# Two 16-dim softmax cores reordered, two residual steps moved into the stages behind them, loads by batch

### Which function is being tuned?

```python
x = layernorm(x + attn(x))            # 16 heads of 16, softmax over 256 keys, then @ w_proj + b_proj
x = layernorm(x + cross(x, ctx))      # 16 heads of 64
x = layernorm(x + moe(x))
x = layernorm(x + rwkv(x))
x = layernorm(x + window(x, ctx, ctx))  # 16 heads of 16, band of 128, no projection
x = layernorm(x + experts(x))         # 8 dense experts, gated
# attn, per batch and head:
p = softmax(scale * q @ k.T); out = p @ v
```

### What was edited?

- Core: the values of a quad, and ScalarE's copy of them, come behind the transposed scores and exponentials of the next pair. q and k lie in four slots of one batch each and are loaded three batches ahead; v is loaded unpadded (256 columns) in both cores and spread by GpSimd; the constants are loaded first.
- qkv stores the parts by batch in two halves, and v unpadded.
- post0 is gone: cross attention loads the self core's output and x by batch, projects, adds, normalises and turns them inside its loop over pairs, one batch ahead, and stores x1.
- post4 is gone: the dense experts load the window core's output and x4 by 512 tokens, turn, add, normalise and turn back inside their own loop, one block ahead.
- The loops of both are written out instead of rolled. In cross the split of the context is spread over more pairs and its stores come one batch later. In rwkv the stores are by batch and the gathers of rows are issued at other steps.

```diff
--- before.py
+++ after.py
...
-NLOAD = 7
-
-
-def load_group(eng, q6, k6, v, qk_parts, v_pad, g, loaded, pieces=range(NLOAD)):
-
-    s = g % 2
+NLOAD = 6
+SLOTS = 4
+
+
+def load_batch(eng, q6, k6, qk_parts, n, loaded, pieces=range(NLOAD)):
+
+    s = n % SLOTS
     for piece in pieces:
-        first, count = ((0, 3), (0, 3), (3, 2), (3, 2), (5, 1), (5, 1), (0, 0))[piece]
+        first, count = ((0, 3), (3, 2), (5, 1))[piece // 2]
         rows = slice(first * DH, (first + count) * DH)
-        if piece == NLOAD - 1:
-            eng.dma_start(v[:, s], v_pad[g * 2 * S:(g + 1) * 2 * S, :].rearrange("(k p) c -> p k c", p=P))\
-                .then_inc(loaded[s], 16)
-        elif piece % 2 == 0:
+        if piece % 2 == 0:
             eng.dma_start(q6[rows, s].bitcast(F32),
-                          qk_parts[g, 0, Q_PARTS[first]].unsqueeze(1).broadcast_to([DH, count, H, S]))\
+                          qk_parts[n, 0, Q_PARTS[first]].unsqueeze(1).broadcast_to([DH, count, H, S // 2]))\
                 .then_inc(loaded[s], 16)
         else:
-            eng.dma_start(k6[rows, s].bitcast(F32), qk_parts[g, 1, 0:count].rearrange("a d h n -> d a h n"))\
+            eng.dma_start(k6[rows, s].bitcast(F32), qk_parts[n, 1, 0:count].rearrange("a d h n -> d a h n"))\
                 .then_inc(loaded[s], 16)
...
-                    sp.dma_start(qk_parts[pair, m // 2, :, m % 2 * 8:m % 2 * 8 + 8]
-                                 .rearrange("g a d h n -> (g d h) a n"), parts[:, s, m].bitcast(F32))\
-                        .then_inc(stored[s], 16)
+                    for half in range(2):
+                        sp.dma_start(qk_parts[2 * g + half, m // 2, :, m % 2 * 8:m % 2 * 8 + 8]
+                                     .rearrange("a d h n -> (d h) a n"),
+                                     parts[:, s, m, :, half * S:(half + 1) * S].bitcast(F32))\
+                            .then_inc(stored[s], 16)
                 wait_apart(sp, v_out, i * 4 + (s * 2 + 4), consts, 64)
-                sp.dma_start(v_pad[tok, :].rearrange("(t p) c -> p t c", p=P),
-                             vp[:, s].rearrange("p t h c -> p t (h c)")).then_inc(stored[s], 16)
-
-            paired(sp, NBLK, body)
+                sp.dma_start(v_rows[tok, :].rearrange("(t p) c -> p t c", p=P), vp[:, s]).then_inc(stored[s], 16)
+
...
-                    nc.vector.tensor_tensor(vp[:, s, t:t + 2, :, 0:DH],
-                                            v_ps[:, t:t + 2].rearrange("p t (h c) -> p t h c", c=DH),
-                                            bv[:].rearrange("p t (h c) -> p t h c", c=DH),
-                                            ALU.add).then_inc(v_out, 1)
+                    nc.vector.tensor_tensor(vp[:, s, t:t + 2], v_ps[:, t:t + 2], bv[:], ALU.add).then_inc(v_out, 1)
...
-        q6 = ph.sb("q6", [P, 2, H, 2 * S], BF16)
-        k6 = ph.sb("k6", [P, 2, H, 2 * S], BF16)
-        v = ph.sb("v", [P, 2, 4, H * 32])
...
+        q6 = ph.sb("q6", [P, SLOTS, H, S], BF16)
+        k6 = ph.sb("k6", [P, SLOTS, H, S], BF16)
+        v = ph.sb("v", [P, SLOTS, 2, H * 32])
+        vx = ph.sb("vx", [P, 2, 2, D])
+        v_set = ph.sem("v_set")
...
+            load_batch(sp, q6, k6, qk_parts, 0, loaded)
+            load_rows(0)
+            load_batch(sp, q6, k6, qk_parts, 1, loaded)
+            load_rows(1)
+            load_batch(sp, q6, k6, qk_parts, 2, loaded)
 
             for n in range(B):
                 for j in range(QUADS):
-                    if n % 2 == 0 and n + 2 < B:
-                        sp.wait_ge(batch_done, n + 1)
-                        load_group(sp, q6, k6, v, qk_parts, v_pad, n // 2 + 1, loaded,
-                                   range(2 * j, min(2 * j + 2, NLOAD)))
-                        if j == 1 and v_rows is not None:
-                            load_rows(n // 2 + 1)
+                    if n + 3 < B:
+                        if j == 0:
+                            sp.wait_ge(batch_done, n + 1)
+                        if j < 3:
+                            load_batch(sp, q6, k6, qk_parts, n + 3, loaded, range(2 * j, 2 * j + 2))
+                    if j == 3 and n + 2 < B:
+                        load_rows(n + 2)
...
-                        if p + 2 == PAIRS and n % 2:
-                            pe.wait_ge(loaded[1 - g], 16 * NLOAD * ((n + 1) // 4 + 1))
+                        if p + 2 == PAIRS:
+                            pe.wait_ge(loaded[(n + 1) % SLOTS], 16 * NLOAD * ((n + 1) // SLOTS + 1))
                         scores((m + 2) // PAIRS, (p + 2) % PAIRS)
                     if m + 1 < B * PAIRS:
                         pe.wait_ge(mcopied, m + 1)
                         maximum_rows(m + 1, (p + 1) % 2)
-                    if p % 2 == 0 and m:
-                        quad = m // 2 - 1
-                        wait_values(quad)
-                        values(quad // QUADS, quad % QUADS)
-                        if p == 0:
-                            pe.drain().then_inc(batch_done, 1)
                     if m == B * PAIRS - 1:
                         pe.wait_ge(mcopied, m + 1)
                     for h2 in range(2):
...
                         mm.then_inc(t_done, 1)
+                    if p % 2 == 0 and m:
+                        quad = m // 2 - 1
+                        wait_values(quad)
+                        values(quad // QUADS, quad % QUADS)
+                        if p == 0:
+                            pe.drain().then_inc(batch_done, 1)
...
             scores(0, 1)
+            pe.wait_ge(ones_set, 1)
             maximum_rows(0, 0)
...
-            def spread(g):
-                pool.wait_ge(v_set, 1)
-                pool.wait_ge(v_loaded, 16 * (g + 1))
-                if g >= 2:
-                    pool.wait_ge(batch_done, 2 * g - 1)
-                nc.gpsimd.tensor_copy(v[:, g % 2].rearrange("p t (h c) -> p t h c", c=32)[:, :, :, 0:DH],
-                                      vx[:].rearrange("p t (h c) -> p t h c", c=DH)).then_inc(v_spread, 1)
+            def spread(n):
+                pool.wait_ge(v_loaded[n % 2], 16 * (n // 2 + 1))
+                if n >= SLOTS:
+                    pool.wait_ge(batch_done, n - SLOTS + 2)
+                nc.gpsimd.tensor_copy(v[:, n % SLOTS].rearrange("p t (h c) -> p t h c", c=32)[:, :, :, 0:DH],
+                                      vx[:, n % 2].rearrange("p t (h c) -> p t h c", c=DH)).then_inc(v_spread, 1)
...
-                    if v_rows is not None and s == 1 and p == 3 and i + 1 < B // 2:
-                        spread(i + 1)
+                    if p == 3 and i * 2 + s + 1 < B:
+                        spread(i * 2 + s + 1)
...
-                    if p % 2 == 0 and m:
-                        copy_out(m // 2 - 1)
                     for h2 in range(2):
                         h = 2 * p + h2
                         act.wait_ge(t_done, n * H + h + 1)
                         act.wait_ge(pv_done, n * QUADS + h // 4 + 1)
                         nc.scalar.activation(probs[:, (h // 4) % 2, h % 4], t_ps[:, h2],
                                              ACT.Exp, scale=scale).then_inc(t_free, 1)
+                    if p % 2 == 0 and m:
+                        copy_out(m // 2 - 1)
 
...
-                for dst, src in ((x, xT), (c, ctxT)):
-                    sp.dma_start(dst[:, s], src[:, tok].rearrange("(k p) n -> p k n", p=P))\
-                        .then_inc(loaded[s], 16)
+                sp.dma_start(c[:, s], ctxT[:, tok].rearrange("(k p) n -> p k n", p=P)).then_inc(loaded[s], 16)
+
+            def load_head(n):
+                tok = slice(n * S, (n + 1) * S)
+                if n >= 2:
+                    sp.wait_ge(summed, n - 1)
+                sp.dma_start(a_T[:, n % 2], self_T[:, tok].rearrange("(k p) n -> p k n", p=P))\
+                    .then_inc(a_loaded[n % 2], 16)
+                sp.dma_start(x0[:, n % 2], x_in[tok, :].rearrange("(t p) c -> p t c", p=P)).then_inc(a_loaded[n % 2], 16)
+
+            def store_head(n):
+                sp.wait_ge(x1_done, n + 1)
+                sp.dma_start(x_out[n * S:(n + 1) * S, :].rearrange("(t p) c -> p t c", p=P), x1[:, n % 2])\
+                    .then_inc(x1_stored[n % 2], 16)
+            load_head(0)
+            sp.dma_start(wp[:], w_proj.rearrange("(k p) n -> p k n", p=P)).then_inc(consts, 16)
+            for t in range(2):
+                sp.dma_start(bp[:, t], b_proj.partition_broadcast(P)).then_inc(consts, 16)
             load(0, 0)
+            load_head(1)
...
+            def store_parts(n, a, k):
+                sp.wait_ge(c_split, n + 1)
+                sp.dma_start(k_parts_out[n, a, :, k * 8:(k + 1) * 8].rearrange("d h n -> h d n"),
+                             c_parts[:, n % 2, a, k].bitcast(F32)).then_inc(c_stored[n % 2], 16)
+
...
-                    if p < 2 * 3:
-                        a, k = divmod(p, KD)
-                        sp.wait_ge(c_split, n + 1)
```

(255 more changed lines are left out.)

169 lines of the change are left out of this document (100 added, 69 removed).

### What does the profiler show before the change?

How to read it: one execution, slowest core, us unless ns; L and a number is a source line. 1 busy time by engine, 2 the same in 40 slices (tenths; PEclk the granted TensorE clock), 3 DMA queues, 4 the chain that set the end, 5 groups by cost and what they waited for, 6 DMA issues and landing times. The chain is left out here.

```text
span 3343.0 us, 53793 instructions
## 1 busy us (share of the span) xinstructions
PE 2750.3 (82%) x19330; PEld 2021.9 (60%) x19330; DVE 1538.9 (46%) x2973; ACT 1191.6 (36%) x2940; POOL 981.4 (29%) x1345
## 2 busy tenths in 40 slices
PE   8577754999999997885999998378785588865998
PEld 4344433777777776775999997145454366643443
DVE  3366654555555554334000000477674366654655
ACT  2377741545545554001222221233342377740000
POOL 5422222443333433212111110554543322220000
PEclk9799987999999999976999999689897799976999
DMA  7766626111111112664555554465662655544110
GB/s 253 167 114 114 114 89 195 39 43 40 47 38 45 43 40 71 215 225 139 188 176 187 176 187 141 107 130 134 144 132 70 107 102 102 102 127 135 38 56 32
DMA packets 251625, 384.95 MB, mean 115 GB/s; under 512 B 30520, under 2 KB 188736, under 8 KB 245280
## 3 DMA queue, kind: packets, MB, share of 16 engines
q1 hardware_dynamic: 225744, 339.40, 38.8%
q10 hardware_dynamic: 19200, 25.17, 2.1%
q0 software_dynamic: 6480, 17.70, 1.8%
HBM read 267.94 MB, written 114.23 MB: 114 GB/s over the span
## 5 line engine op out<-in xcount | busy, mean ns | idle before, releaser
L1091 POOL TENSOR_TENSOR cross_probs<-cross_probs,cross_rsum 128x1024 f32<-128x1024 f32 x128 | 242.5, 1895 | 480.8 <-DVE cross_rsum L1068 480.8
L1975 PEld LDWEIGHTS moe_hT_ps<-moe_xgT,moe_w 128*128 128x128 f32 x2272 | 267.5, 194 | 5.5 <-issue 2.0
L1975 PE MATMUL moe_hT_ps<-moe_xgT,moe_w 128*128 128x128 f32 x2272 | 268.1, 277 | 1.4 <-ACT moe_xgT L2020 1.4
L2155 DVE COPY moe_y<-moe_y_ps 128x256 f32<-128x256 f32 x71 | 30.2, 425 | 494.1 <-PE moe_y_ps L1986 494.1
L1986 PE MATMUL moe_y_ps<-moe_w,moe_hT 128*128 x1136 | 257.0, 379 | 0.6 <-DVE moe_y L2155 0.6
L1014 ACT ACTIVATE cross_probs<-cross_s_ps,cross_nmax 128x256 f32<-128x256 f32 x512 | 235.6, 475 | 3.9 <-DVE cross_nmax L1062 3.9
L2268 PE MATMUL ffn_y_ps<-ffn_w,ffn_xt 128*128 128x512 f32 x512 | 234.5, 613 | 2.5 <-issue 2.4
L2028 ACT ACTIVATE moe_hT<-moe_hT_ps 128x512 f32<-128x512 f32 x142 | 84.9, 598 | 406.8 <-PE moe_hT_ps L1975 406.8
L1986 PEld LDWEIGHTS moe_y_ps<-moe_w,moe_hT 128*128 128x128 f32 x1136 | 210.3, 190 | 26.7 <-issue 1.0
L466 DVE TENSOR_REDUCE window_nmax<-window_s_ps 128x4 f32<-128x1024 f32 x128 | 156.7, 1224 | 115.6 <-PE window_s_ps L389 115.6
L466 DVE TENSOR_REDUCE self_nmax<-self_s_ps 128x4 f32<-128x1024 f32 x128 | 154.1, 1204 | 112.1 <-PE self_s_ps L385 112.1
(11 more groups left out here) (258 smaller groups left out, 5697.4 us busy)
## 6 DMA issues: line engine op xcount, KB each, us to landing
moe_w<-in_w_T SPq DMA_DIRECT2D x79, 1024.0 KB, 5.0
scratch_cross_T<-cross_o_sb SPq DMA_DIRECT2D x128, 128.0 KB, 1.8
post_o<-scratch_cross_T SPq DMA_DIRECT2D x8, 2048.0 KB, 10.2
scratch_qk_parts<-qkv_parts SPq DMA_DIRECT2D x32, 384.0 KB, 2.6
scratch_x<-post_xo ACTq DMA_DIRECT2D x24, 512.0 KB, 3.5
scratch_rwkv_parts<-rwkv_parts SPq DMA_DIRECT2D x64, 192.0 KB, 3.1
scratch_y_sorted<-moe_y SPq DMA_DIRECT2D x71, 128.0 KB, 1.7
scratch_v_pad<-qkv_vp SPq DMA_DIRECT2D x8, 1024.0 KB, 5.5
```

The lines of the kernel that those rows point to most:

```text
L1091: nc.gpsimd.tensor_tensor(probs[:, p % 2], probs[:, p % 2], rsum[:, p % 2].unsqueeze(2).broadcast_to([P, 4, S]), ALU.mult)\
L1975: mm = nc.tensor.matmul(hT_ps[:, j % 2, c, f * P:(f + 1) * P], w1[:, j % W1_BUFS, k, (4 * c + f) * P:(4 * c + f + 1) * P], xgT[:, j % 2, k ...
```

### What were the times without the change?

| | before |
|---|---|
| time, median of 3 runs | 3338.23 us (3335.22 to 3354.95) |
| the profiled execution, its own time | 3344.96 us |
| its span in the profile | 3343.0 us |
| busy: PE, PEld, DVE, ACT, POOL | 82%, 60%, 46%, 36%, 29% |
| mean granted TensorE clock | 0.907 of full speed |

### What was expected?

It took load stalls and waits behind ScalarE's output copy to slow the cores, gaps the fused steps, and TensorE to fill cross; 43 + 30 + 21 + 15 + 26 + 19 = 154 us off 3338 gave 3184, 8 in 10 between 3110 and 3250.

### Faster or slower?

The kernel now needs 4.5% less time.

| | before | after |
|---|---|---|
| time, median of 4 runs | 3337.78 us (3335.22 to 3354.95) | 3190.88 us (3187.62 to 3192.51) |
| ratio | | 0.9554, 95% interval 0.9522 to 0.9586 |
| span of the profiled execution | 3343.0 us | 3190.6 us |
| mean granted TensorE clock | 0.907 | 0.930 |
| busy: PE, DVE, ACT | 82%, 46%, 36% | 85%, 48%, 39% |

A forecast was written before the change was run, and what follows sets the result against it.

The forecast's parts named there:

- the new order: Both cores: exponentials no longer follow the output copy and its 0.42 us wait; 16 us off self core, 5 masked.
- the first fused step: Between self core and cross: 82 us of the 119 us gap go, cross's loop gets longer; net 26 us off.
- the second fused step: Ahead of the dense experts: 61 of 101 us go, 42 come back in seven blocks; net 19 us off.
- Loads: Both cores: stalls from q and k issued late between stores go, 43 and 30 us; smaller first loads 15 us.
- qkv's stores: qkv's stores, twice as many and half as long, were taken as even.

### Why the time was forecast well and four of its terms were not

The kernel got 147 us faster, 3337.8 to 3190.9, where 154 had been forecast. The main cause is the loading of q and k by batch, three batches ahead: that alone, on the kernel before, took 87.5 us off its span. The fused second residual step gave 62 us, the fused first one 10, the moved gathers of rwkv 15, and the new order of the values took back 17 to 20. By stages, with 86 us for the loads and 20 for the order, these make 153 us, and the span fell by 152 (3343.0 to 3190.6). That the total came within 7 us of the forecast is luck: the new order was forecast 41 us too well and the first fused step 16, the second fused step 43 us too badly and the gathers 15.

- **Loads, forecast 73 us in the two loops and 15 at their starts, measured 62 and 24.** The size held; the reason given, pieces issued late between stores while the DMA engines at 60% have room, did not. Two batches of q, k and v, 4 MB, had to arrive within the 21.5 us between the first issue (387.8) and the need (409.3); the DMA engines were 92% busy at 168 GB/s for 27 us, TensorE stood for 5.9 us, and then the engines were 5% busy for 25 us. After, they are 59% busy at 118 GB/s over two batches (36 us), and no quad waits for a load. An earlier issue was no cure: with all pieces issued together at the first quad, the kernel before became 0.7% slower. TensorE still waited 27.4 us for loads in the self core (34.2 before), the output's stores, now queued behind 4 MB, held VectorE for 45.1 us, and the granted clock of that core fell from 0.92 to 0.87. The stores landed 19.3 us after their issue, in the burst of the kernel before 11.7. What the cure owes to the earlier start, to the smaller slots, and to v without its padding (0.5 MB less of the 4 for two batches, in the first core alone) no run separates.
- **The new order, forecast 21 us faster, measured 20 us slower in the two cores.** This is the step whose mechanism failed, and the largest miss but one. The forecast took ScalarE's 0.42 us wait ahead of its output copy for time on the path and credited 0.25 us per quad; that TensorE has a chain of its own was said but not followed. With the old order put back in the kernel after, the time fell from 3190.9 to 3174.1 us and the two cores by 6.2 and 13.9. TensorE ran back to back but for one wait per quad, 0.60 us, for maxima that come from its own scores by way of VectorE and GpSimd. ScalarE was not in that loop. The way from scores to maxima to rows stayed at 2.54 us; the new order lengthened TensorE's own sequence between these rows and the next scores from 1.75 to 1.86 us, and with it each quad from 4.29 to 4.41 us. In the windowed attention's core, where TensorE also adds the masks, it went from 1.90 to 2.10 us, and the quad from 4.69 to 4.89. Why the same instructions take longer in that sequence stays open.
- **The first fused step (projection, residual and norm, now inside cross attention), forecast net 26 us, measured 10.** The gap ahead of the cross attention fell by 75 us (82 forecast). The step's TensorE work in cross was sized well, 39.8 us against 46, but the cross loop grew by 61, so the waits were 22 us, not 10. Two of them show once per batch: the residual on VectorE stands ahead of a copy that TensorE's values need (0.7 us), and ScalarE copies the turned rows later than the next projection needs them (1.0 us). Another 4 us came in the gap behind the loop.
- **The second fused step (residual and norm, now inside the dense experts), forecast net 19 us, measured 62.** The gap was right (61 us). The 42 us charged to the experts' loop did not come: it took 271.0 us instead of 271.7. The transposes cost 14.2 us, not 28. VectorE's residual made TensorE wait 5.3 us in all, where 2 us for each of seven blocks had been charged. In exchange the loop lost a load wait of 5.8 us and ran at a granted clock of 1.00 instead of 0.97.
- **The gathers of rwkv, issued at other steps of its loop, forecast nothing, measured 15 us.** With the gathers at their old place rwkv took 376.1 us instead of 361.7, because the issue of four indirect DMAs kept GpSimd for 4.9 us ahead of a product that TensorE waits for.
- **qkv's stores, forecast even.** With the loads alone changed, these stores included, the self core's scores begin 9 us earlier, at 123 us. That shows no loss, but no run isolates the stores.

### What carries over to other kernels?

Before moving an operation for the sake of an engine's wait, follow the recurrence, the chain of operations that closes on itself once per turn of the loop: the wait worth removing is on the engine that otherwise runs back to back, here TensorE, which waited for its own scores' maxima. When a double buffer is loaded in bursts, compare the DMA share inside and outside the burst; a share of 92% followed by 5% asks for loads spread over the whole time, which smaller slots and an earlier start gave here, and not for an earlier burst. A step fused into a full loop costs its work plus the places where its helpers stand in line: put it where the host loop has slack on every engine it uses, and time the loop's longer turns one by one.

### What did the runs show of the hardware?

- After 5.9 us of idleness TensorE's next four scores took 1.01 us, against 0.60 us in the steady loop of the same kernel. The granted clock was 1.00 of 2.4 GHz ahead of the pause, 0.51 (about the lower level, 1.2 GHz) for the 3.1 us behind it (415.2 to 418.3), and 1.00 again from there. The mean over the self core was 0.92 before, with the stalls, and 0.97 after, with the same matmuls.
- A row of eight fp32 transposes of 128 columns on TensorE took 1.04 us in the experts' loop, 0.13 us each; the record of a single one, which overlaps the next, lasts 0.27.
- Four indirect DMAs in a row, of 128 rows each, kept GpSimd for 4.9 us, about 1.25 us from one issue to the next.
